# Attention and butterfly layer on eight cores: a head's sums in 256 contiguous columns, another order of the early work and of VectorE's

### What is the reference?

```python
q_amp = split(softplus(x @ Wq_amp.T));  k_amp = split(softplus(x @ Wk_amp.T))
q_phi = split(pi * tanh(x @ Wq_phi.T)); k_phi = split(pi * tanh(x @ Wk_phi.T))
q_amp = q_amp / sqrt(mean(q_amp * q_amp, -1) + 1e-6)      # k_amp likewise
scores = (q_amp*cos(q_phi) . k_amp*cos(k_phi) + q_amp*sin(q_phi) . k_amp*sin(k_phi)) / sqrt(8) * exp(log_scale[h])
attn = softmax(where(causal, scores, -inf)) @ split(x @ Wv.T)
x = layernorm(x + merge(attn) @ Wo.T)
h = butterfly(x @ W_exp + b_exp, up_weights)               # 9 stages over 512 features
y = butterfly(gelu(h + up_bias), down_weights) @ W_con + b_con + down_bias
out = layernorm(x + y)
```

### Which lines change?

Four things are done together. (1) The sums of a head lie in 256 contiguous columns: a bank of `ps_o` holds eight heads with both query tiles, so one product covers both tiles. The sums of key tiles 0 to 7 are copied out, the half of the second tile is cleared on TensorE, the later key tiles are summed there, and the two are added on VectorE. (2) TensorE makes all amplitudes before the first mean squares, spreads unit 1 before the values, and warms longer first; its later warming stands before the attention. (3) The squares of units 0 and 1 are done on GpSimd. (4) VectorE takes unit 4 before unit 3, the high stages of `down_feat` before unit 2's angles, and unit 3 after the turned up weights; some steps of TensorE move by a few slots.

```diff
+HALVES = BANK // NQ
-STEPS = ((("spread", 2), 0), (("spread", 3), 1), (("spread", 4), 5), (("up_lo", 0), 7), (("up_lo", 1), 8), (("up_mid", 0), 12), (("up_mid", 1), 13),
-         (("up_turn", 0), 24), (("up_turn", 1), 25), (("down_mid", 0), 27), (("down_mid", 1), 28), (("down_lo", 0), 30), (("down_lo", 1), 31), (("o_turn", 0), 34),
-         (("attn_turn", 0), 35), (("wo", 0), 36), (("x1_turn", 0), 39))
+UNIT_ORDER = (0, 1, 2, 4, 3)
+STEPS = ((("spread", 2), 0), (("spread", 3), 1), (("spread", 4), 5), (("up_lo", 0), 7), (("up_lo", 1), 9), (("up_mid", 0), 13), (("up_mid", 1), 15),
+         (("up_turn", 0), 24), (("up_turn", 1), 25), (("down_mid", 0), 27), (("down_mid", 1), 28), (("down_lo", 0), 33), (("down_lo", 1), 34), (("o_turn", 0), 36),
+         (("attn_turn", 0), 37), (("wo", 0), 38), (("x1_turn", 0), 40))
+FIRST_WARM = 18
...
         def spread_bank(u):
-            return (ps_s[:, 1, :], ps_o[:, 1, :])[u]
+            return ps_s[:, 1, :]
...
+        def late_sums(b):
+            return ps_o[:, b, :].rearrange("p (i q) -> p i q", i=HALVES)[:, :, NQ - P:NQ]
...
             def scores(sl):
                 if sl.n == 0:
                     pe.wait_ge(edge_ready, 1)
-                    pe.wait_ge(tanh_done, 4)
-                    pe.wait_ge(normed, 1)
-                    keep_warm(ps_s[:, 0, :], WARM)
+                    pe.wait_ge(normed, 2)
                     pe.wait_ge(first_placed, 16 * 2 * len(PRODUCTS))
...
             def values(sl):
-                    pe.wait_ge(normed, 2)
+                    pe.wait_ge(tanh_done, NU)
...
-                heads = range(2 * sl.first, 2 * (sl.first + sl.used))
                 a = EDGE * sl.kt
-                for g in range(0, len(heads), GH):
-                    for t in range(a // P, QT):
-                        lo, hi = max(a, t * P), (t + 1) * P
-                        for h in heads[g:g + GH]:
-                            j, blk = h % GH, h // GH
-                            col = (h // 2 - sl.first) * sl.w
-                            ins = pe.matmul(ps_o[32 * j:32 * j + VW, t, blk * P + lo - t * P:(blk + 1) * P], v_ext[:, sl.kt, h, :],
-                                            prob[:, sl.n % NPROB, h % 2, col + lo - a:col + hi - a], start=False,
-                                            stop=(sl.n == tile_ends[t] and blk == H // GH - 1))
+                for b in range(QT):
+                    if sl.n == late_from[b]:
+                        pe.wait_ge(sums_taken, b + 1)
+                        pe.matmul(late_sums(b), zeros[:, 0:P], zeros[:, 0:HALVES * P].rearrange("p (i q) -> p i q", i=HALVES), start=True, stop=False)
+                for h in sl.heads:
+                    j, blk = h % GH, h // GH
+                    col = (h // 2 - sl.first) * sl.w
+                    at = blk % HALVES * NQ
+                    ins = pe.matmul(ps_o[32 * j:32 * j + VW, blk // HALVES, at + a:at + NQ], v_ext[:, sl.kt, h, :],
+                                    prob[:, sl.n % NPROB, h % 2, col:col + sl.w], start=False, stop=(sl.kt in sums_at and blk % HALVES == HALVES - 1))
                 ins.then_inc(pv_done, 1)
...
-            keep_warm(ps_m[:, 0, :], 12)
+            keep_warm(ps_m[:, 0, :], FIRST_WARM)
             pe.wait_ge(amp_w_loaded, 16)
             amplitudes(0)
             amplitudes(1)
             pe.wait_ge(phi_w_loaded, 16)
             phases(0)
-            pe.wait_ge(heads_ready, 1)
-            mean_squares(0)
             amplitudes(2)
             amplitudes(3)
             amplitudes(4)
+            pe.wait_ge(heads_ready, 1)
+            mean_squares(0)
             mean_squares(1)
             phases(1)
+            phases(2)
             pe.wait_ge(strips_ready, 1)
-            phases(2)
             pe.wait_ge(amp_sum, 2)
             spread(spread_bank(0), 0).then_inc(spread_made, 1)
             phases(3)
             pe.wait_ge(amp_sum, NU)
             phases(4)
+            pe.wait_ge(normed, 1)
+            spread(spread_bank(1), 1).then_inc(spread_made, 1)
             for u in range(2, NU):
                 mean_squares(u)
...
-            pe.wait_ge(tanh_done, 5)
-            spread(spread_bank(1), 1).then_inc(spread_made, 1)
+            pe.wait_ge(tanh_done, 4)
+            keep_warm(ps_s[:, 0, :], WARM)
...
+            def square(u):                                  # on GpSimd, ahead of the scale's five operations
+                pool.wait_ge(amp_sum, u + 1)
+                pool.tensor_tensor(soft[:, UNITS[u]], amp[:, UNITS[u]], amp[:, UNITS[u]], ALU.mult).then_inc(squared, 1)
+            square(0)
+            square(1)
...
-            def take_sums(t, pieces):
-                dve.wait_ge(pv_done, tile_ends[t] + 1)
-                n = BANK // pieces
-                for i in range(pieces):
-                    dve.tensor_copy(o_sb[:, t, i * n:(i + 1) * n], ps_o[:, t, i * n:(i + 1) * n]).then_inc(sums_taken, 1)
+            def take_first_sums():
+                both = o_sb[:, :, :].rearrange("p t (b i q) -> p b i t q", b=QT, i=HALVES)
+                for b in range(QT):
+                    dve.wait_ge(pv_done, sums_end[0][b] + 1)
+                    dve.tensor_copy(both[:, b, :, :, :], ps_o[:, b, :].rearrange("p (i t q) -> p i t q", i=HALVES, t=QT)).then_inc(sums_taken, 1)
+            def add_late_sums():
+                for b in range(QT):
+                    dve.wait_ge(pv_done, sums_end[1][b] + 1)
+                    dve.tensor_tensor(sums_of(1, b), sums_of(1, b), late_sums(b), ALU.add).then_inc(sums_taken, 1)
...
             softplus(0)
-            square(0)
             bound(2)
             softplus(1)
-            square(1)
             bound(3)
+            dve.wait_ge(scale_loaded, 32)
+            dve.tensor_reduce(over[:, :], scale_sb[:, :], AXX, ALU.max).then_inc(scale_max, 1)
             softplus(2)
             bound(4)
-            dve.wait_ge(scale_loaded, 32)
-            dve.tensor_reduce(over[:, :], scale_sb[:, :], AXX, ALU.max).then_inc(scale_max, 1)
...
-            values(3)
-            for u in (0, 4, 1):
+            normalise(1)
+            for u in V_ORDER:
                 values(u)
-            normalise(1)
-            values(2)
             half_angle(1)
             turn(1)
             split(1)
-            for u in (2, 3, 4):
+            for u in (2, 3):
                 normalise(u)
+            dve.wait_ge(coef_loaded, 16 * 3)
+            dve.wait_ge(ffn_loaded, 16 * 2)
+            for bit in (1, 0):
+                hi_stage(1, down_feat[:, :, :], bit, down_hi_done)
+            normalise(4)
+            for i in (0, 1):
+                take_up(("up_lo", i))
             half_angle(2)
             turn(2)
             split(2)
             for i in (0, 1):
-                take_up(("up_lo", i))
+                take_up(("up_mid", i))
+            for bit in (0, 1):
+                hi_stage(0, up_feat[:, :, :], bit, up_hi_done)
+            half_angle(4)
+            turn(4)
+            split(4)
+            for i in (0, 1):
+                take_turn(i)
+            dve.wait_ge(tail_loaded, 16 * 3)
+            link(dve.tensor_tensor(up_bias_sb[:, :], up_bias_sb[:, :], up_feat[:, :, D], ALU.add))
             half_angle(3)
             turn(3)
             split(3)
-            for i in (0, 1):
-                take_up(("up_mid", i))
-            half_angle(4)
-            turn(4)
-            split(4)
-            dve.wait_ge(coef_loaded, 16 * 3)
-            for bit in (0, 1):
-                hi_stage(0, up_feat[:, :, :], bit, up_hi_done)
...
-            dve.wait_ge(ffn_loaded, 16 * 2)
-            for i in (0, 1):
-                take_turn(i)
-            dve.wait_ge(tail_loaded, 16 * 3)
-            link(dve.tensor_tensor(up_bias_sb[:, :], up_bias_sb[:, :], up_feat[:, :, D], ALU.add))
-            for bit in (1, 0):
-                hi_stage(1, down_feat[:, :, :], bit, down_hi_done)
+            take_first_sums()
             for i in (0, 1):
                 take_down(("down_mid", i))
             for i in (0, 1):
                 take_down(("down_lo", i))
-            take_sums(0, 1)
             attend(0)
             turn_x1(0)
-            take_sums(1, 2)
+            add_late_sums()
             attend(1)
```

More of the change, by code:

```diff
@@ L90, in __init__ @@
         self.n, self.kt, self.first, self.used, self.w = n, kt, first, used, w
+        self.heads = range(2 * first, 2 * (first + used))
 def make_slots():
@@ L113, in layer @@
     begins = {min(first_slot[kt] for kt in TILES[u]): u for u in range(NU)}
-    tile_ends = [max(sl.n for sl in slots if sl.kt < (t + 1) * P // EDGE) for t in range(QT)]
+    sums_end = [[max(sl.n for sl in slots if sl.kt < (t + 1) * P // EDGE and any(b == (h // GH) // HALVES for h in sl.heads)) for b in range(QT)] for t in range(QT)]
+    sums_at = (P // EDGE - 1, KT_ORDER[-1])
+    late_from = [min(sl.n for sl in slots if sl.kt >= P // EDGE and any(b == (h // GH) // HALVES for h in sl.heads)) for b in range(QT)]
```

(32 more changed lines are left out.)

### What did one profiled run look like?

How to read it: one execution, slowest core, us unless ns; L and a number is a source line. 1 busy time by engine, 2 the same in 40 slices (tenths; PEclk the granted TensorE clock), 3 DMA queues, 4 the chain that set the end, 5 groups by cost and what they waited for, 6 DMA issues and landing times.

```text
span 106.1 us, 4166 instructions; the slowest of 8 cores (104.3 to 106.1 us)
## 1 busy us (share of the span) xinstructions
PE 82.4 (78%) x1614; PEld 56.6 (53%) x1615; DVE 58.3 (55%) x129; ACT 57.2 (54%) x85; POOL 40.4 (38%) x90
## 2 busy tenths in 40 slices
PE   2779398969479999999998593039999977779940
PEld 2364133629367767767664271026777764657730
DVE  5672619559949940998999805951242221233331
ACT  0405048799893587788898654003675569230220
POOL 4991000899779887898750000000000020002030
PEclk9999958999976999999999999855899999999999
DMA  0999370000360171026473300000000000000011
GB/s 8 263 186 291 126 218 6 0 0 3 104 182 23 49 201 53 0 55 170 132 202 102 102 6 9 0 0 6 0 6 0 6 9 0 6 0 6 3 36 29
DMA packets 7228, 6.90 MB, mean 65 GB/s; under 512 B 1314, under 2 KB 6308, under 8 KB 7204
## 3 DMA queue, kind: packets, MB, share of 16 engines
q1 hardware_dynamic: 6628, 6.32, 21.1%
q10 hardware_dynamic: 576, 0.27, 1.2%
HBM read 2.91 MB, written 0.13 MB: 29 GB/s over the span
## 4 chain that ended last, share of the span: by engine, by line
PE 43%; DVE 21%; issue 18%; ACT 7%; DMA 4%; DVEq 1%; POOL 1%; POOLq 1%; ACTq 0%
PE ps_o L532 10%; PE ps_m L367 6%; PE ps_s L506 6%; PE ps_s L360 5%; DMA w_sb<-w_in 4%; PE ps_s L392 3%; PE ps_m L386 3%; DVE hi_a L941 3%; DVE hi_b L941 3%; ACT phase L664 2%; DVE parts L920 2%; ACT phase L658 2%; DVE amp L859 2%; DVE up_feat L992 1%; DVE up_feat L943 1%
## 5 line engine op out<-in xcount | busy, mean ns | idle before, releaser
L689 ACT ACTIVATE prob<-ps_s 128x960 f32<-128x960 f32 (+11 forms) x42 | 34.9, 862 | 22.0 <-PE ps_s L511 21.7
L532 PE MATMUL ps_o<-prob,v_ext 128*9 128x128 f32 (+7 forms) x768 | 24.2, 246 | 1.3 <-issue 1.3
L830 POOL TENSOR_TENSOR rstd<-lnv,minus_half 128x1 f32<-128x1 f32 x4 | 2.2, 555 | 46.8 <-DVE lnv L980 46.8
L532 PEld LDWEIGHTS ps_o<-prob,v_ext 128*9 128x9 f32 x768 | 12.9, 91 | 5.7 <-issue 2.0
L506 PE MATMUL ps_s<-kq_words 64*128 64x256 f16 (+15 forms) x256 | 15.4, 225 | 0.7 <-issue 0.7
L506 PEld LDWEIGHTS ps_s<-kq_words 64*128 64x128 f16 x256 | 6.7, 95 | 9.1 <-issue 8.6
L360 PE MATMUL ps_s<-xT_sb,w_sb 128*128 128x512 f32 (+1 forms) x12 | 8.1, 830 | 1.3 <-DMA w_sb<-w_in 1.3
L511 PE MATMUL ps_s<-one_hot,mask_keys 64*128 64x32 bf16 (+5 forms) x84 | 8.0, 186 | 0.2 <-issue 0.2
L367 PE MATMUL ps_m<-down_feat,mid_wide 128*32 128x128 f32 x32 | 2.7, 419 | 6.3 <-DVE down_feat L943 6.3
L650 ACT ACTIVATE soft<-ps_s 128x512 f32<-128x512 f32 x4 | 2.4, 597 | 9.3 <-PE ps_s L360 9.3
L701 ACT ACTIVATE hidT<-ps_s,up_bias_sb 128x128 f32<-128x128 f32 x8 | 2.3, 369 | 8.2 <-PE ps_s L584 4.4
(11 more groups left out here) (150 smaller groups left out, 170.8 us busy)
## 6 DMA issues: line engine op xcount, KB each, us to landing
kq_words<-parts SPq DMA_DIRECT2D x18, 128.0 KB, 2.4
xT_sb<-xT SPq DMA_DIRECT2D x4, 256.0 KB, 5.9
kq_words<-first_parts SPq DMA_DIRECT2D x6, 128.0 KB, 2.7
lo_sb<-lo_coef SPq DMA_DIRECT2D x1, 512.0 KB, 6.9
kq_words<-parts SPq DMA_DIRECT2D x6, 64.0 KB, 2.2
up_feat<-up_x SPq DMA_DIRECT2D x1, 258.0 KB, 2.9
w_sb<-w_in ACTq DMA_DIRECT2D x2, 128.0 KB, 5.3
down_feat<-down_x SPq DMA_DIRECT2D x1, 256.0 KB, 2.6
```

Of the source, the lines that this page charges most:

```text
L532: ins = pe.matmul(ps_o[32 * j:32 * j + VW, t, blk * P + lo - t * P:(blk + 1) * P], v_ext[:, sl.kt, h, :], prob[:, sl.n % NPROB, h % 2, col ...
L689: ins = act.activation(prob[:, sl.n % NPROB, :, 0:n], ps_s[:, 2 * s:2 * s + 2, 0:n], ACT.Exp, scale=DOWN)
```

### What were the times without the change?

| what | before |
|---|---|
| time, median of 3 | 107.86 us (107.08 to 108.38) |
| profiled execution: its time | 107.68 us |
| its span, slowest core | 106.1 us (cores 104.3 to 106.1) |
| PE (TensorE) busy | 82.4 us, 78% |
| DVE (VectorE) busy | 58.3 us, 55% |
| ACT (ScalarE) busy | 57.2 us, 54% |
| POOL (GpSimd) busy | 40.4 us, 38% |
| chain that ended last | PE 43%, DVE 21%, issue 18%, ACT 7%, DMA 4% |

### What was expected?

TensorE was taken to bound the attention loop, ScalarE's exponentials close behind, with idling its largest piece; 6.3 + 2 + 1.3 + 3.5 + 0.5 - 1.5 = 12.1 us takes 107.9 to about 96.0 us, range 92.0 to 101.5.

### Did it help?

Change in run time: -12.3%.

The kernel after took 94.36 us (median of 4, 94.16 to 94.87) where the kernel before took 107.67 us in the same comparison: a ratio of 0.877, 95% interval 0.869 to 0.885, 13.3 us less. The prediction was 96.0 us with a range of 92.0 to 101.5. The times of the experiments are medians over the executions in which neither die was over 1% longer than the other at a lower granted clock and that took at most 1.5% longer than the kernel's fastest; where only one or two remained, it is said.

A forecast was written before the change was run, and what follows sets the result against it.

The forecast's parts named there:

- The contiguous sums: Products of the attention sums: 256 contiguous columns gain 0.5 us by fewer instructions, against 1.5 us lost to new waits.
- The stall and the slow clock behind it: TensorE before its first step on down_feat: 6.3 us of stall and about 2 us of slow clock go.
- The wait for the turned up weights: TensorE's up_turn wait in the attention: its 1.31 us should go too.
- fewer instructions: Products of the sums: contiguous columns cut instructions, not columns, so only 0.5 us is gained.
- new waits: TensorE waits for VectorE's copy of each sums bank before clearing; down_mid's copies come behind those: 1.5 us lost.
- The reading that wide products are bound by their columns: Sums' matmuls: 768 share 24.2 us, 31 ns each; columns bind wide ones, so the gain is 0.5 us.
- The head: Stretch before the attention: amplitudes first, squares on GpSimd and spread 1 early bring the first scores some 3.5 us sooner.
- The idle 1.84 us before the first mean squares: Before the attention: TensorE waited 1.84 us for unit 0's squares before amplitudes 2 to 4; part of the 3.5 us.
- the waits of 2.05, 1.41 and 3.68 us: Before the first scores: TensorE waited 2.05 us for the last tanh, spread unit 1 in 1.41, warmed for 3.68.
- The feared end: VectorE late to unit 3 and sums, two TensorE stalls over 5 us, no head gain: 109.5 us; slower by over 1% 0.03.

### Why was the prediction right, and which of its terms were not?

**The main cause.** The kernel became faster by 13.3 us chiefly because VectorE's work was put into another order: before, it did the two high butterfly stages of the contracting weights (4.4 us of VectorE's time) only after everything else, and TensorE, which needed them at slot 27, stood idle for 6.3 us and then worked at a granted clock of 0.51. With VectorE's new order alone the kernel before went from 108.4 to 101.1 us (7.3 us; this is the fastest of four executions, but the mean span of the cores over all four fell by 7.4 us too); with the one move of those stages alone, to 103.0 us (5.2 us); with that move undone in the finished kernel it went from 94.4 to 100.3 us (6.0 us, or 5.0 us when both are set against the kernel before on their own chip), with an idle 4.35 us and a clock of 0.50 back in the trace. The second cause is the stretch before the attention (the head): with all of it put back, the finished kernel took 99.3 us (4.9 us more, 4.5 us set against the kernel before). The contiguous sums bring the rest, about 1 to 2 us.

**The stall and the slow clock behind it (forecast 6.3 + 2 us): right in mechanism, too large.** The move gives 5.2 us alone, and 5.0 to 6.0 us when it is undone in the finished kernel. Alone, it left TensorE waiting 2.4 us for the turned up weights in the mean of the cores, where it had been 1.2 us, since VectorE reached that work about 2 us later; on the core with the longest wait, 3.0 us, the clock fell to 0.66 there. VectorE's idle stretch that the move was to fill was 2.8 to 3.8 us long, and the two stages, 4.6 us long in their old place, took 5.5 to 5.6 us in it. The idle time in front of a step is no full measure of what its removal gives: TensorE only arrives sooner at the next thing that it lacks. The Trainium skill, "TensorE: Matmul & The Clock Gate", section "What's actually happening", says that "the default state is throttled, and activity releases the throttle"; the trace agrees, with a clock of 0.98 in the stretch in which the 4.35 us of idling began, 0.50 in the next, and 0.84 in the one after.

**The wait for the turned up weights (forecast 1.3 us): right, but only with the rest of the order.** It is gone in the kernel after. The whole order gained 2.1 us more than the one move. For these three terms (the stall, the slow clock and this wait) together 9.6 us were forecast and 7.3 us measured.

**Where the missing 2 us of these terms went.** With VectorE's new order alone, 7.5 us of waits for the contracting and the turned up weights were gone in the mean of the cores (6.3 and 1.2 us), but TensorE's idle time as a whole fell by only 5.1 us, from 19.8 to 14.7. Other waits had come up. The largest is one that the prediction had not weighed: TensorE stands idle for "issue", with no semaphore behind it, 2.4 us in the mean before (1.9 to 2.7 on the eight cores) and 3.4 us with the new order (2.1 to 5.0), so 1.0 us more. Next come 0.7 us for the result of the first layer norm on VectorE and 0.4 us for ScalarE's exponentials. That "issue" is TensorE's stream of instructions falling behind is argued from the rows, not shown: it comes in pieces of 0.2 to 1.5 us at unrelated instructions, and it is less when a long stall is there (before the sums' products 0.2 us in the mean with the 4.35 us stall put back into the finished kernel, 1.1 us without it).

**The contiguous sums (forecast 0.5 us for fewer instructions, 1.5 us lost to new waits): wrong, and in sign.** With the sums put back by tile the finished kernel took 95.4 and 96.4 us in place of 94.4, and the mean span of its cores at a granted clock of 0.97 or more was 93.4 us in place of 91.9. The reading that wide products are bound by their columns holds: the busy time of the sums' products fell by 1.0 us of 24.2 with a third fewer of them. But 768 matmuls became 512, each with its weight load, and TensorE's idle time for "issue" in the whole kernel, 2.7 to 5.2 us on the eight cores with sums by tile (mean 4.2), is 1.3 to 2.5 us with contiguous ones (mean 1.9). That the number of instructions is what sets this idle time is argued, not shown: the copies and waits around the sums changed with it. The new waits were small as well: VectorE came early enough with its copies, and the trace of the kernel after shows 0.3 us before the first contracting step of the low stage where 1.5 us were charged.

**The head (forecast 3.5 us): right that it sets the time of what follows, too small, and with other shares than thought.** It measured 4.5 to 4.9 us; the first scores came 5.9 us sooner on the slowest core, at 28.9 in place of 34.7 us. The idle 1.84 us before the first mean squares was not the whole price of having them ahead of amplitudes 2 to 4: with only that order put back the finished kernel took 98.2 us, 3.2 to 3.8 us more. TensorE was idle for 2.48 us there, and the four amplitude matmuls behind the wait took 3.68 us on the slowest core, at a clock of 0.54, in place of 1.88 us (2.0 to 3.7 us on the eight cores); all of it stands ahead of the first tanh (21.66 against 18.00 us). Moving the squares to GpSimd made no difference: with them back on VectorE the kernel took 94.5 us. The Trainium skill, "GPSIMD Engine Reference", section "Elementwise — side-by-side cycle accounting", has GpSimd 1.96 times slower than VectorE for an f32 `tensor_tensor` add of 2048 elements; here, for a product of 512 columns, it was 1.04 to 1.09 us against 0.69 us, 1.5 to 1.6 times, and the 0.4 us more cost nothing. The earlier spread of unit 1 and the earlier warming, on which the prediction's account of the head rested for the most part (the waits of 2.05, 1.41 and 3.68 us), were worth about 1.0 us: with them late again the mean span of the cores at a clock of 0.97 or more was 92.9 us in place of 91.9.

**The sum.** 12.1 us were forecast and 13.3 us measured. That they are so close is in part luck, for errors of opposite sign met: the terms of VectorE's order were 2.3 us too large, the head 1.0 to 1.4 us and the contiguous sums (1.0 us of loss forecast) 1.6 to 3.0 us too small. The feared end, VectorE late for unit 3 and for the sums, did not come: the longest such waits of the kernel after are 0.3 to 0.7 us.

### What carries over to other kernels?

Work of an engine that depends on nothing current belongs in its idle stretch ahead of the work that others wait for. Check that it fits there (here 2.8 to 3.8 us of idle time for 5.5 us of work), and which wait the next engine meets once the first is gone: here 9.6 us of waits and slow clock gave 7.3 us. An idle gap of TensorE in a serial stretch can cost more than its length, for the clock can fall behind it to half: 2.5 us idle made 3.2 to 3.8 us. A product over 256 contiguous columns was better here than two products over the same columns, by about 1 to 2 us, although their columns bound the busy time; that the count of instructions is the reason is not shown.

### What did the runs show of the hardware?

Without long stalls TensorE still stood idle with no semaphore outstanding, 0.2 to 1.5 us at a time. In all it was 2.1 to 5.0 us on the eight cores with VectorE's new order alone and 2.7 to 5.2 us in the finished kernel with sums by tile, both with 768 matmuls of the sums, and 1.3 to 2.5 us in the finished kernel with 512.

VectorE's two high stages of the contracting weights, the same instructions each time, took 4.6 us on every core where they ran with GpSimd idle (the kernel before, and the finished kernel with the stages late again). They took 5.4 to 5.6 us where GpSimd was at work beside them (the finished kernel, and the kernel before with the stages early). No run changed GpSimd's work alone, so that it is the cause is not isolated.

The same idle time of TensorE, 2.48 us, was followed by four wide matmuls in 2.0 us on one core and in 3.7 us on another.

Small products whose results go to four groups of PSUM partitions in turn run close together: the last 96 of the sums, 48 to 80 columns wide, took 1.53 us, 16 ns each (the ends of matmuls are modelled; the starts lie 14 ns apart).
